# Scaling the expert results one pick at a time, ahead of their additions, and splitting ScalarE's one-hots of the third list

**Profiler page.** The page is one execution under the profiler, slowest core; times in us unless marked ns, Lnnn a source line. Parts: engine busy times, 40 slices in busy tenths (PEclk is TensorE's granted clock), DMA queues, the critical chain, the costliest instruction groups (busy, mean ns, idle before and its releaser), DMA issues. The chain is left out here.

```text
span 729.3 us, 14441 instructions
## 1 busy us (share of the span) xinstructions
PE 598.0 (82%) x4076; PEld 500.6 (69%) x4076; DVE 490.4 (67%) x1151; ACT 312.0 (43%) x813; POOL 374.4 (51%) x363
## 2 busy tenths in 40 slices
PE   1978878799899999988995986759888796599990
PEld 1756766688788887778985864448876574378880
DVE  5775799789988899996465774484667245353223
ACT  3433445322222224454646555626333475544432
POOL 5415335576666666635551373335564563257760
PEclk9959999899999999999998997889899998799995
DMA  7517444343344334634962353125443271155525
GB/s 206 196 33 263 122 116 130 88 138 109 109 118 131 114 111 157 202 114 140 363 218 72 108 192 111 49 82 157 120 149 103 76 248 60 48 166 167 163 67 180
DMA packets 49850, 100.19 MB, mean 137 GB/s; under 512 B 9129, under 2 KB 18641, under 8 KB 49649
## 3 DMA queue, kind: packets, MB, share of 16 engines
q1 hardware_dynamic: 38304, 78.72, 34.6%
q0 software_dynamic: 9536, 19.55, 8.5%
q10 hardware_dynamic: 1936, 1.01, 0.5%
HBM read 83.19 MB, written 16.06 MB: 136 GB/s over the span
## 5 line engine op out<-in xcount | busy, mean ns | idle before, releaser
L582 POOL DMA_INDIRECT results<-fsc,rows x149 | 153.6, 1031 | 256.9 <-ACT fsc L1070 241.5
L574 POOL DMA_INDIRECT fsc<-sorted_tokens,tokens x149 | 150.9, 1013 | 66.6 <-issue 42.7
L834 PE MATMUL ps<-fsc,wsb 128*128 128x128 f32 x1192 | 164.2, 282 | 0.3 <-issue 0.2
L834 PEld LDWEIGHTS ps<-fsc,wsb 128*128 128x128 f32 x1192 | 148.8, 196 | 9.6 <-issue 6.7
L1763 DVE TENSOR_TENSOR fsc<-ps,b1T 128x512 f32<-128x512 f32 x78 | 53.7, 688 | 97.7 <-PE ps L834 92.9
L1080 ACT ACTIVATE fsc<-fsc 128x512 f32<-128x512 f32 x78 | 49.1, 630 | 136.4 <-DVE fsc L1763 136.4
L857 PE MATMUL ps<-big,fsc 128*128 x624 | 88.9, 287 | 21.9 <-ACT fsc L1080 16.2
L857 PEld LDWEIGHTS ps<-big,fsc 128*128 128x128 f32 x624 | 78.4, 197 | 27.7 <-issue 27.4
L841 PE MATMUL ps<-fsc,wsb 128*128 128x128 f32 x568 | 77.1, 279 | 10.9 <-DVE fsc L1758 10.9
L1062 ACT ACTIVATE fsc<-ps 128x128 f32<-128x128 f32 x149 | 40.6, 272 | 97.5 <-PE ps L813 97.3
L1758 DVE TENSOR_TENSOR fsc<-ps,fsc 128x512 f32<-128x512 f32 x71 | 49.0, 690 | 45.0 <-PE ps L841 36.1
(11 more groups left out here) (267 smaller groups left out, 859.8 us busy)
## 6 DMA issues: line engine op xcount, KB each, us to landing
wsb<-in_gu SPq DMA_DIRECT2D x71, 512.0 KB, 3.6
wsb<-in_w SPq DMA_DIRECT2D x78, 256.0 KB, 3.0
big<-results SPq DMA_DIRECT2D x24, 256.0 KB, 4.9
sorted_tokens<-xn SPq DMA_DIRECT2D x16, 256.0 KB, 2.0
fsc<-sorted_tokens,tokens POOLq DMA_INDIRECT x149, 3.1
results<-fsc,rows POOLq DMA_INDIRECT x149, 2.7
x<-in_x SPq DMA_DIRECT2D x4, 512.0 KB, 7.9
dw<-in_dw SPq DMA_DIRECT2D x1, 2048.0 KB, 8.0
```

The source lines that it names most:

```text
L574: pool.indirect_dma_start(xg[n % NXG], None, sources[s], bass.IndirectOffsetOnAxis(ap=tokens[s % 2][:, b:b + 1].bitcast(u32), axis=0))\
L582: pool.indirect_dma_start(res_d, bass.IndirectOffsetOnAxis(ap=rows[s % 2][:, b:b + 1].bitcast(u32), axis=0), yb[n % NYB], None).then_inc(y ...
L834: ins = mm(bank[at][:, cols(fc)], ws[n % NWS][:, cols(fc)], xgT[n % NXT], start=True, stop=True)
```

**Old kernel.**

| | before |
|---|---|
| time, median of 3 runs | 733.81 us |
| profiled execution, its own time | 731.0 us |
| span of the profiled execution | 729.3 us |
| TensorE busy, share of the span | 598.0 us, 82% |
| VectorE (DVE) | 490.4 us, 67% |
| ScalarE (ACT) | 312.0 us, 43% |
| GpSimd (POOL) | 374.4 us, 51% |
| ScalarE's scaling instructions (L1129) | 112 of 128x128, 385 to 390 ns each at the median |

**Reference program.**

```python
x = L0_attn_x
xn = _layernorm(x, axis=-1)
x = x + _L0_attn_ref(xn, ...) + _L0_ffn_ref(xn, ...)   # top-2 of 8 experts, weights of the two picks sum to 1
xn = _layernorm(x, axis=-1)
x = x + _L1_attn_ref(xn, ...) + _L1_ffn_ref(xn, ...)   # _L1_attn_ref: minGRU; top-2 of 8 experts again
```

**Modification.** ScalarE scales the results of the second pick two slots ahead of their addition and those of the first pick one slot ahead; before, it scaled both in the slot of the addition. The additions move one to two slots back. For the third list ScalarE makes one chunk of one-hots instead of two, half of it in each of two slots, and VectorE makes three. The semaphores count twice as finely.

```diff
-ACT_HOT = (3, CHUNKS, 2, CHUNKS)
+ACT_HOT = (3, CHUNKS, 3, CHUNKS)
-RESULTS_ADD_AT = (5, 6, 8, 9)
+RESULTS_ADD_AT = (7, 8, 9, 10)
...
-      1: dict(add=(4, 5, 7, 8), moments=(6, 9), ...
+      1: dict(add=(6, 7, 8, 9), moments=(8, 9), ...
-      2: dict(add=(5, 6, 8, 9), moments=(10, 11), ...
+      2: dict(add=(7, 8, 9, 10), moments=(10, 11), ...
...
-            def one_hot(s, k):
+            def one_hot(s, k, halves=(0, 1)):
...
-                for i in range(k * PIECE, (k + 1) * PIECE):
+                for i in range(k * PIECE + halves[0] * PIECE // 2, k * PIECE + (halves[-1] + 1) * PIECE // 2):
                     ins = fn(hot[:, i * P:(i + 1) * P], lane[:], ACT.Abs, bias=low[:, i:i + 1], scale=-1.0)
-                ins.then_inc(hot_far, 1)
+                ins.then_inc(hot_far, len(halves))
+                if halves[-1] == 0:
+                    return
                 mine = hot[:, k * PIECE * P:(k + 1) * PIECE * P]
-                act.wait_ge(hot_far, k - ACT_HOT[s] + 1 + hots_before(s))
+                act.wait_ge(hot_far, 2 * (k - ACT_HOT[s] + 1 + hots_before(s)))
                 fn(mine, mine, ACT.Relu, bias=ones[:, 0:1], scale=-1.0).then_inc(hot_built, 1)
...
                 for k in range(HG):
-                    if b == at["add"][k]:
-                        scale_results(a, k)
+                    for p in range(2):
+                        if b == at["add"][k] - 1 - p:
+                            scale_results(a, k, p)
...
-                if b == at["build"]:
-                    for k in range(ACT_HOT[s + 1], CHUNKS):
-                        one_hot(s + 1, k)
+                for k in range(ACT_HOT[s + 1], CHUNKS):
+                    for half in range(2):
+                        if b == at["build"] + 1 + half:
+                            one_hot(s + 1, k, (half,))
...
-            def scale_results(s, k):
+            def scale_results(s, k, p):
...
-                for p in range(2 if s < NS - 1 else 1):
-                    to = result(s * HG + k, 1 - p)
-                    for j in range(TPS):
-                        at = (1 - p) * HT + k * TPS + j
+                to = result(s * HG + k, p)
+                for j in range(TPS):
+                    at = p * HT + k * TPS + j
...
-                    if s == NS - 1 and b in RESULTS_ADD_AT:
-                        scale_results(NS - 2, RESULTS_ADD_AT.index(b))
+                    for k in range(HG):
+                        for p in range(2):
+                            if s == NS - 1 and b == RESULTS_ADD_AT[k] - 1 - p:
+                                scale_results(NS - 2, k, p)
...
-                dve.wait_ge(scaled, r + 1)
+                dve.wait_ge(scaled, 2 * (r + 1) if s < NS - 1 else 2 * HG * s + k + 1)
```

More of the change, by code:

```diff
@@ L75 @@
 AT = {0: dict(scaled=-1, pace=6, ranks=2, gap=3, ranked=3, build=6, building={7: 2, 8: 2, 9: 2, 10: 2}, chunks=(8, 9, 10, 11), experts=11, listed=12),
-      1: dict(add=(4, 5, 7, 8), moments=(6, 9), scales=(10, 11, 12), mine=(13, 13, 14, 14), theirs=(13, 13, 14, 14), store=(15, 16, 16, 17),
+      1: dict(add=(6, 7, 8, 9), moments=(8, 9), scales=(10, 11, 12), mine=(13, 13, 14, 14), theirs=(13, 13, 14, 14), store=(15, 16, 16, 17),
               xT=(14, 14, 15, 15), xT_evict=(15, 15, 16, 16), proj=(15, 16, 17, 18), proj_evict=(16, 17, 18, 19),
@@ L79 @@
               chunks=(26, 27, 28, 28), experts=26, listed=28),
-      2: dict(add=(5, 6, 8, 9), moments=(10, 11), scales=(12, 13, 14), mine=(15, 15, 16, 16), theirs=(15, 15, 16, 16), store=(17, 18, 18, 19),
+      2: dict(add=(7, 8, 9, 10), moments=(10, 11), scales=(12, 13, 14), mine=(15, 15, 16, 16), theirs=(15, 15, 16, 16), store=(17, 18, 18, 19),
               xT=(16, 16, 17, 17), xT_evict=(17, 17, 18, 18), proj=(17, 18, 19, 20), proj_evict=(18, 19, 20, 21),
@@ L1124, in scale_results @@
                     act.wait_ge(y_last[k], 32)
-                for p in range(2 if s < NS - 1 else 1):
-                    to = result(s * HG + k, 1 - p)
-                    for j in range(TPS):
-                        at = (1 - p) * HT + k * TPS + j
-                        ins = fn(to[:, j * D:(j + 1) * D], to[:, j * D:(j + 1) * D], ACT.Identity, scale=wgt[s % 2][:, at:at + 1])
+                to = result(s * HG + k, p)
+                for j in range(TPS):
+                    at = p * HT + k * TPS + j
+                    ins = fn(to[:, j * D:(j + 1) * D], to[:, j * D:(j + 1) * D], ACT.Identity, scale=wgt[s % 2][:, at:at + 1])
                 ins.then_inc(scaled, 1)
@@ L1207, in _ @@
             for k in range(HG):
-                scale_results(NS - 1, k)
+                scale_results(NS - 1, k, 1)
         @block.vector
```

**Estimate beforehand.** The prediction took the hand-over between VectorE and ScalarE's same-slot scaling to bound the kernel where the change acts. From 733.8 us it took 20 (additions), 1 (stage 0) and 5 (one-hots): 708, stated as 709 us, range 699 to 720.

**Effect.** Change in run time: -5.6%.

The changed kernel takes 693.06 us (median of 4 runs, 692.11 to 693.42) against 733.68 us: ratio 0.9441, 95% interval 0.9416 to 0.9466, so 40.6 us less.

A forecast was written before the change was run, and what follows sets the result against it.

The forecast's parts named there:

- a hand-over binds the kernel there, not a busy engine: At the additions, VectorE waits for ScalarE's same-slot scaling before the next bias; these waits sum to 38.7 us.
- 20 us for eight additions, 2.5 us each: Last two stages: scaling ahead saves 2.5 us on each of eight additions, 20 us in all.
- The prediction's own bounds: Per addition, at least 1.6 us go, at most the whole wait of some 4.3 us.
- ScalarE would pace the three slots in a row: Three new slots in a row hold two half groups; scaling still costs 2.45 us a group, so ScalarE paces them.
- One-hots, 5 us: Where ScalarE makes one-hots and TensorE idles 8.10 us: halving ScalarE's share removes 5 us of the idle time.
- Stage 0, 1 us: Stage 0's slots are long and hide nearly all of the scaling already, so only 1 us is gained.
- The other side: Two scalings fill slots, additions crowd layer-norm moments, third list reaches gathers late: 738 us; slower by over 0.5%: chance 0.02.

**Why the prediction was wrong in size.**

The main cause of the 40.6 us: before, ScalarE scaled the results inside the slot of the addition, so that 2.45 us of scaling stood in one chain with VectorE's additions, VectorE's GRU step and the bias of the next block. The change takes the scaling out of that chain. VectorE's waits for it fell from 38.7 to 2.3 us. With the scaling and its additions changed alone, the one-hots left as they were, the kernel took 700.9 us, 33.4 us less. With the additions moved but the scaling left in their slot the waits were 40.1 us and the kernel took 729.0 us; with the scaling ahead and the additions left in their old slots it took 691.5 us. So it is the scaling ahead, and not the place of the additions, that pays.

Point by point:

- **That a hand-over binds the kernel there, not a busy engine: right.** Busy times of ScalarE and VectorE in the two stretches of additions hardly changed, the stretches lost 14.1 and 17.0 us.
- **20 us for eight additions, 2.5 us each: the step that failed.** They gave 13.8 us in stage 2 and 16.9 in stage 3, by the starts of the same GELU instructions in the two traces: 30.7 in all, 3.8 each. The price was read from one pair of slots, 3.83 us without an addition and 6.84 with one. But of the four slots with an addition in stage 3 that was the cheap kind: 9.34, 6.85, 6.85 and 9.23 us. In the two dear ones VectorE has a GRU step behind the addition, about 2.7 us from its first to its last instruction, which also had to wait for the scaling; the rows below, from the kernel before, show the first of them. The pair set an addition without a GRU step against a slot that had one. Put against 3.3 us for a plain slot, the four cost 19.1 us, 4.8 each, and not 3.0. After the change the four slots with additions take 4.77, 5.15, 4.41 and 3.69 us, which is 1.2 us over a plain slot, close to the 1.4 us of VectorE's additions that the prediction left standing. So 14.3 of the 16.9 us of stage 3 lie in these four slots and 2.7 in the two beside them. Leaving VectorE's additions standing was right; the price they were taken from was too small. The prediction's own bounds, 1.6 to 4.3 us for each addition, hold the 3.8; it chose 2.5, too near the lower one. This step makes up 10.7 of the 13.3 us by which its terms fall short of the traces.

```profile
603.82 0.69 DVE L1665 TENSOR_TENSOR x<-x,big 128x512 f32<-128x512 f32 x1 [4.70 <-ACT big L1129]
604.55 0.69 DVE L1672 TENSOR_TENSOR x<-x,big 128x512 f32<-128x512 f32 x1
605.16 0.74 DVE L1773 SCALAR_TENSOR_TENSOR scr<-ps,bzh,scr 128x512 f32<-128x512 f32 x1
605.94 0.69 DVE L1776 SCALAR_TENSOR_TENSOR scr<-scr 128x512 f32<-128x512 f32 x1
606.66 1.22 DVE L1781 TENSOR_TENSOR_SCAN scr<-scr 128x512 f32<-128x512 f32 x1
607.81 0.67 DVE L1763 TENSOR_TENSOR fsc<-ps,b1T 128x512 f32<-128x512 f32 x1
```

- **The clock was not in the sum, and is a small part of the miss.** Over the two stretches of additions TensorE's granted clock was 0.79 on the mean; behind the waits GRU products took 2.04 us in place of 1.02, that is, they ran at 1.2 instead of 2.4 GHz. With TensorE kept busy by extra matmuls in three of these waits the products behind them took 1.10 us, but the slots with an addition in stage 3 kept their 9.34, 6.85, 6.85 and 9.23 us to a hundredth, whether their clock rose or fell, and only the slot behind the last addition got shorter, by 2.2 us; the kernel took 2.6 us less. TensorE had slack in the slots with an addition.
- **That ScalarE would pace the three slots in a row that scale two picks each: one of three.** The first of them waited for TensorE (4.17 us of idle time ahead of VectorE's bias), in the second VectorE worked without a pause, and only in the third did GELU and the addition (1.30 us) wait for the scaling.
- **One-hots, 5 us: right.** 5.9 us by the GELU starts; with this part alone the kernel took 726.0 us, a ratio of 0.9898 (0.9854 to 0.9942). At the first one-hots 9.6 us were gained; 3.7 of them were lost again until the list was read, a stretch in which VectorE builds a chunk more and TensorE twice waits for it, 1.06 and 1.04 us. How much of the 3.7 us is the extra chunk's share stays open.
- **Stage 0, 1 us: too little.** 2.7 us. VectorE had waited 1.93 us there for a lump of 2.44 us of scaling, and no longer does. Runs with the same code in this stretch differ by 0.8 us, so the 2.7 holds only to about that much.
- **The other side (two scalings filling the slots, the moments crowded, the list late): one of three, and small.** The list was read 8.1 us earlier, and the waits for the scaling all but vanished. But one slot of stage 2 now has an addition, layer-norm moments and a GRU step on VectorE: it takes 7.26 us and the next 5.62, against 5.64 and 3.33 where the additions stay in their old slots. Over this part of stage 2 the later place costs 2.6 us in the traces.

Splitting the picks over two slots is worth about 4 us by the medians, at the edge of the noise: with both scaled one slot ahead the kernel took 697.2 us.

**What to carry to other kernels.**

When two engines wait for each other inside one slot, price the slot by walking the chain from its beginning to the same point of the next, through all instructions that stand behind the wait on the waiting engine, and do it for each kind of slot; one cheap pair of neighbours misled here by a third. Producing an operand a slot early, on an engine that had room, took 3.6 us on the mean out of each slot with an addition in stage 3. A low clock behind a wait was here a sign of the wait, and a cost only in the one slot where the slowed engine was on the chain.

**What the runs showed of the hardware.**

Extra matmuls in TensorE's waits held its clock at the full rate: in the two slots of stage 3 that had them the granted clock was 1.00 against 0.82 and 0.66, and the GRU product behind the first took 1.10 us against 2.04. The kernel still took only 2.6 us less, where 5 to 8 had been expected. Without the extra matmuls the slow products stood behind 4.15 and 5.97 us of idle time of TensorE. The loss of rate itself is of the kind that the Trainium skill describes in "TensorE: Matmul & The Clock Gate", Part 1, by which the array falls from 2.4 to 1.2 GHz when it has been idle; the 2.04 and 1.02 us of the same product agree with the two rates.

The scaling's price does not lie in its elements alone: 128 columns take 385 to 390 ns at the median, and 1024 columns in one instruction, the last step of the one-hots, 1.15 us, three times as long for eight times the columns. The Trainium skill, "ScalarE: Activation LUTs", What ACT_TABLE_LOAD costs, gives about 280 ns + 0.833 ns per column for an instruction with one per-partition operand, which makes 387 ns for 128 columns, an estimate from that page's figures, and the trace agrees.
